# Third attention of a small vision tower: the value sums of images 8 to 15 spread over the first four pairs

## The edit

Groups 0 and 1 now use banks 2 and 3 instead of 0 and 2, and groups 2 and 3 use banks 2 and 3 again. The 64 matmuls of groups 2 and 3 no longer stand in one block ahead of the pairs: in pairs 0 to 3, one image (8 matmuls) is summed ahead of the next pair's scores and one behind them. ScalarE copies group 2 after the exponentials of pair 2 and group 3 after those of pair 4. TensorE waits for a group's copy at the even pair that first needs it, and ahead of reusing its bank. The wait for the copied keys inside the helper falls away; the one ahead of its first call stays.

```diff
-VALUE_BANKS = (0, 2, 1, 3)
+VALUE_BANKS = (2, 3, 2, 3)
...
-            for b in range(4):
-                if b == 2:
-                    exponentials(2, 0)
+            def last_values_copied(b):
+
                 act_e.wait_ge(s_vps, 4 + b + 1)
...
-            for p in range(1, PAIRS - 1):
+            for b in range(2):
+                last_values_copied(b)
+            for p in range(PAIRS - 1):
                 exponentials(2, p)
-                if p in (2, 3):
-                    bias_in_stream(p - 2)
+                if p in (2, 4):
+                    last_values_copied(2 + (p - 2) // 2)
+                if p in (3, 5):
+                    bias_in_stream((p - 3) // 2)
...
-            def last_value_sums(b):
-
-                pe.wait_ge(s_kev, b + 1)
-                for i in range(4):
+            def last_value_sums(b, images=range(4)):
+
+                if b >= 2:
+                    pe.wait_ge(s_v, 4 + b - 1)
+                for i in images:
...
-                ins.then_inc(s_vps, 1)
+                if images[-1] == 3:
+                    ins.then_inc(s_vps, 1)
...
                 scores(2, 0)
-                last_value_sums(2)
-                last_value_sums(3)
                 for p in range(PAIRS):
                     if p + 2 < PAIRS:
                         row_scores(p + 2)
                     if p in (PAIRS - 3, PAIRS - 2):
+                        pe.wait_ge(s_v, 4 + p - 2)
                         pe.wait_ge(s_wcen, 2)
                         pe.wait_ge(s_on, 2 * PAIRS + PAIRS // 2)
                         centred_projection(0, p - (PAIRS - 3), False)
+                    if p < 4:
+                        last_value_sums(2 + p // 2, (2 * (p % 2),))
                     if p + 1 < PAIRS:
                         scores(2, p + 1)
-                    if p == 0:
-                        pe.wait_ge(s_v, 8)
+                    if p < 4:
+                        last_value_sums(2 + p // 2, (2 * (p % 2) + 1,))
+                    if p % 2 == 0:
+                        pe.wait_ge(s_v, 4 + p // 2 + 1)
                     weighted_values(p)
```

## The program it belongs to

```python
def _L1_attn_ref(x, qkv_w, qkv_b, out_w, out_b):
    EMBED = 256
    HEADS = 16
    HEAD_DIM = EMBED // HEADS
    b, n, _ = x.shape
    qkv = (jnp.einsum('bne,fe->bnf', x, qkv_w) + qkv_b).reshape(b, n, 3, HEADS, HEAD_DIM)
    q, k, v = (qkv[:, :, 0], qkv[:, :, 1], qkv[:, :, 2])
    scores = jnp.einsum('bnhd,bmhd->bhnm', q, k) / jnp.sqrt(jnp.float32(HEAD_DIM))
    attn = jax.nn.softmax(scores, axis=-1)
    out = jnp.einsum('bhnm,bmhd->bnhd', attn, v).reshape(b, n, EMBED)
    return jnp.einsum('bne,fe->bnf', out, out_w) + out_b
h = h + _L1_attn_ref(_layernorm(h, axis=-1), L1_attn_qkv_w, L1_attn_qkv_b, L1_attn_out_w, L1_attn_out_b)
```

## The kernel as it stood

| what | value |
| --- | --- |
| time, median of 3 runs | 364.17 us (363.68 to 365.55) |
| the profiled execution's own time | 365.47 us |
| its span in the profile | 363.6 us |
| TensorE (PE) busy | 344.2 us, 95% of the span |
| VectorE / ScalarE / GpSimd busy | 233.5 / 196.1 / 137.5 us |
| TensorE's share of the chain that ended last | 76% |
| mean granted TensorE clock | 0.994 |

### Its profile

How to read it: one execution, slowest core, us unless ns; L and a number is a source line. 1 busy time by engine, 2 the same in 40 slices (tenths; PEclk the granted TensorE clock), 3 DMA queues, 4 the chain that set the end, 5 groups by cost and what they waited for, 6 DMA issues and landing times.

```text
span 363.6 us, 9925 instructions
## 1 busy us (share of the span) xinstructions
PE 344.2 (95%) x3935; PEld 295.8 (81%) x3935; DVE 233.5 (64%) x512; ACT 196.1 (54%) x392; POOL 137.5 (38%) x145
## 2 busy tenths in 40 slices
PE   7999899898988999999999999999999999999994
PEld 6856667686657989999999999999999678676653
DVE  4656788897859466555555555555557464666687
ACT  5267943786464344445445444544543786425772
POOL 0046761472250256555666544444440002341000
PEclk9999999999989999999999999999999999999999
DMA  8930000000560244454444455444500000000001
GB/s 289 399 148 1 3 5 31 1 4 4 170 179 2 57 139 135 156 154 143 127 137 142 139 153 153 126 140 138 147 19 2 0 0 4 4 6 2 3 0 67
DMA packets 14865, 32.08 MB, mean 88 GB/s; under 512 B 2480, under 2 KB 4464, under 8 KB 14576
## 3 DMA queue, kind: packets, MB, share of 16 engines
q1 hardware_dynamic: 13328, 30.48, 26.6%
q10 hardware_dynamic: 1504, 1.13, 0.9%
HBM read 30.91 MB, written 0.69 MB: 87 GB/s over the span
## 4 chain that ended last, share of the span: by engine, by line
PE 76%; DVE 9%; ACT 8%; issue 2%; DMA 2%; ACTq 1%; SPq 1%; POOL 1%; DVEq 0%
PE psum L1271 76%; DMA km<-in_experts 2%; ACT L584 1%; DVE xn L901 1%; ACT region L855 1%; ACTq L563 1%; DVE km L1197 1%; ACT ah L744 1%; ACT region L679 1%; SPq L390 1%; DVE nt L898 1%; DVE nt L896 1%; ACT e L691 1%; ACT sq L597 1%; DVE rt L1126 1%
## 5 line engine op out<-in xcount | busy, mean ns | idle before, releaser
L1271 PE MATMUL psum<-xh,split_all 128*128 128x296 f32 x544 | 122.1, 299 | 0.0
L501 POOL TENSOR_TENSOR split_all<-km,split_all 128x768 fp32r<-128x768 f32 x34 | 62.6, 1844 | 81.3 <-ACT split_all L723 81.3
L1271 PEld LDWEIGHTS psum<-xh,split_all 128*128 128x128 f32 x544 | 91.6, 188 | 0.1
L1271 PE MATMUL psum<-xl,split_all 128*128 128x296 f32 (+1 forms) x288 | 85.4, 301 | 0.3 <-POOL xl L544 0.3
L744 ACT ACTIVATE ah<-rt 128x296 fp32r<-128x296 f32 x64 | 28.9, 452 | 72.7 <-DVE rt L1126 65.9
L1271 PEld LDWEIGHTS psum<-xl,split_all 128*128 128x128 f32 (+1 forms) x288 | 53.3, 187 | 1.2 <-issue 0.5
L1271 PE MATMUL psum<-ah,split_all 128*128 128x296 f32 x272 | 48.7, 300 | 1.7 <-ACT ah L744 1.6
L1128 DVE TENSOR_TENSOR al<-rt,ah 128x296 fp32r<-128x296 f32 x60 | 28.1, 468 | 31.0 <-ACT ah L744 31.0
L1123 DVE TENSOR_TENSOR rb<-psum,wb 128x296 f32<-128x296 f32 x60 | 28.0, 466 | 25.3 <-ACT psum L742 25.3
L1271 PEld LDWEIGHTS psum<-ah,split_all 128*128 128x128 f32 x272 | 40.6, 188 | 2.7 <-ACT ah L744 2.1
L1126 DVE TENSOR_TENSOR rt<-rb,psum 128x296 f32<-128x296 f32 x60 | 27.8, 463 | 4.8
(11 more groups left out here) (225 smaller groups left out, 578.6 us busy)
## 6 DMA issues: line engine op xcount, KB each, us to landing
km<-in_experts SPq DMA_DIRECT2D x34, 384.0 KB, 4.1
wb<-weights SPq DMA_DIRECT2D x32, 296.0 KB, 3.8
w_sb<-in_w SPq DMA_DIRECT2D x2, 1024.0 KB, 8.5
region<-in_x SPq DMA_DIRECT2D x6, 296.0 KB, 4.8
region<-in_w_lin ACTq DMA_DIRECT2D x6, 128.0 KB, 5.2
qkv_sb<-in_qkv_w SPq DMA_DIRECT2D x1, 768.0 KB, 4.8
cst<-in_consts SPq DMA_DIRECT2D x1, 502.5 KB, 7.1
out<-x SPq DMA_DIRECT2D x2, 148.0 KB, 1.8
```

Of the source, the lines that this page charges most:

```text
L501: nc.gpsimd.tensor_tensor(wl[i], ring[i], wh[i].bitcast(f32), ALU.subtract)\
L1271: return nc.tensor.matmul(out_, lhsT, rhs, start=start, stop=stop, skip_group_check=True)
```

## A guess before measuring

The prediction took TensorE's own work to set the pace in the third attention. From 364.17 us, -0.8 for closed gaps and +0.15 for changes of operand shape gave 363.5 us, between 362.4 and 364.9.

## Timing with the edit

Change in run time: -0.33%.

The changed kernel takes 363.09 us (median of 20 runs, 361.48 to 363.91), against 364.53 us before (20 runs). The ratio is 0.9967 with a 95% interval of 0.9953 to 0.9982: about 1.2 us less, somewhere between 0.7 and 1.7 us (the two medians alone lie 1.44 us apart). It is a real gain, and less than 0.5%.

The account below looks back on a forecast made before the run.

Parts of the forecast that it names:

- Moved work is no gain by itself: Third attention: 64 matmuls, 3.65 us, are moved as eight pieces of 0.46 us each; TensorE's own work stays as it is.
- The new waits are covered: Third attention: the new waits should be covered, and ScalarE's extra copy fits in a pair of about 3 us.
- the margin of GpSimd's diagonals: Diagonals end at 312.27, 0.28 us ahead of the scores that need them; a piece ahead of the scores widens that.
- The gaps: Three TensorE stretches marked "issue", 1.15 us in all, read as instruction supply falling behind; perhaps two close, about -0.8 us.
- The price of a piece: Third attention: eight more changes of operand shape, taken for 0.02 us each or 0.15 us in all.
- The way named as the strongest to a slower kernel: Each piece drains the array, 0.2 us, 1.6 us in all; gaps only move: 365.8 us; slower by over 0.5%: chance 0.07.

## Looking back

### Why the prediction was right, and where its terms were off

The forecast was 363.5 us, between 362.4 and 364.9; 363.09 us was measured. The way was right, and the nearness of the number is in part luck, as two of its terms missed by about as much against each other.

**The main cause.** TensorE works through the pairs of the third attention faster than its instructions arrive. In the kernel before, a pair without a gap is 106 matmuls with their weight loads in 2.47 us, and TensorE stood idle three times, about 126 matmuls apart, which cost 1.76 us in all. Spreading 64 slower value matmuls over pairs 0 to 3 gives 122 matmuls in 3.65 us there, and the trace has no such gap from the first scores to the last exponentials. That is the gain: the stretch from the first scores to the last weighted values fell from 25.30 to 24.42 us, the kernel from 364.53 to 363.09 us (ratio 0.9967). With the 64 matmuls put back in one block and every other edit kept, the gaps came back and the kernel took 364.36 us, ratio 1.0001. With ten extra matmuls in each of pairs 1 to 4 of the kernel before, the gaps went too, and 4.8 us of added work lengthened the stretch by 3.05 us. These runs show that the gaps go when the stream is slowed and that the gain goes with them. That they are instruction supply is read from their distance, 126 or 127 matmuls in all three traces that have gaps (the kernel before, the block put back, four extra matmuls a pair), and from the start of a transfer on the instruction queue 2.2 to 2.5 us ahead of the end of every one of them.

**Moved work is no gain by itself: right, but it did not stay the same.** The forecast held that TensorE sets the pace, that the 3.65 us of the block are moved and not saved, and that TensorE's own work stays as it is, eight pieces of 0.46 us. Nothing was saved by the move: TensorE's busy time went from 344.2 to 343.9 us in the whole kernel. But in the stretch it rose from 24.06 to 24.33 us, as the pieces cost more than the block (below).

**The new waits are covered: right.** Between the first scores and the last exponentials the chain of the changed kernel holds nothing but TensorE. The extra copies on ScalarE and the new waits for them show nowhere in it. The forecast also held that the margin of GpSimd's diagonals, 0.28 us for pair 2, would widen: it was 2.0 us (done at 307.01, scores at 309.05).

**The gaps: right mechanism, size too small.** The forecast read 1.15 us from the marks "issue", took it for instruction supply, and expected two of three gaps to close, -0.8 us. All three closed. They had cost 1.76 us: a mark covers only the time behind the drawn end of the last matmul, and a pair with a gap was 0.5 to 0.7 us longer than one without. The size also changes from trace to trace: the same order of TensorE's work, with the block put back, took 25.82 us where the kernel before took 25.30.

**The price of a piece: the step that failed.** The forecast took 0.02 us for each of the eight new changes of operand shape, 0.15 us in all, and gave no row for it. A piece of 8 matmuls took 0.59 us where 8 of the block took 0.46, so the eight cost 1.07 us. With both images of a pair in one piece of 16, a piece took 1.02 us: 0.16 us is paid once a piece, and the stretch fell to 23.81 us, though the whole time, 363.09 us, shows nothing of it. The way named as the strongest to a slower kernel (each piece drains the array, 0.2 us a piece, 1.6 us in all, and the gaps only move elsewhere) gave no row for its price either, but had it nearly right; it fell because the gaps did not move elsewhere. The Trainium skill, "TensorEngine Tiling (Array Packing)", section Key Properties, says that changing the tiling mode drains TensorE; the trace agrees so far as a price of 0.16 us a piece goes, but no run here shows a drain as such.

**The sum.** Two misses offset each other, which is luck: about 1 us too little for the gaps and 0.9 us too little for the pieces. The forecast change of -0.65 us (to 363.5 us) stands beside -0.88 us in the traced stretch and -1.2 us in the times.

**Left open.** The supply's own mechanism was not taken apart. Gap ends lie 3.4 to 4.0 us apart, and no run changed the supply itself, with the matmuls left as they are. The longest such distance, 4.02 us with the block put back, comes from a transfer that started 1.7 us behind the last gap's end and not 1.2. Why it started late, no run shows.

### What to carry to other kernels

A busy TensorE can still be short of instructions: where "issue" gaps come back every 120 to 130 short matmuls, mixing in longer ones that have to run anyway hides them, as long as the mix is slow enough. Per 126 matmuls the gaps stayed here at 3.3 us (four extra matmuls a pair) and were gone at 3.6 us (one piece of 16 a pair) and above. Read the cost of such a gap from the distance between equal points of two rounds, not from the mark. When a block is cut up, price each piece for its change of shape (0.16 us here) and cut no finer than the gaps need.

### What the runs showed of the hardware

- Where TensorE ran dry, gap ends lay 126 or 127 matmuls, each with its weight load, and 3.4 to 4.0 us apart; I read this as the pace of the instruction supply. Pairs of 106 matmuls in 2.47 us and of 110 in 2.90 us had gaps; four pairs in a row of 122 matmuls in 3.65 us or in 3.49 us had none, and neither had the one pair of 106 in 2.47 us behind them. The Trainium skill, "Runtime: NRT & Kernel Launch", section Instruction fetch mechanics, says that instructions come in blocks of 16 KiB, 256 of them, fetched while the current block runs. The distance between gaps, 252 to 254 matmuls and loads, agrees with that. It also says that this fetch is hidden, because the sequencer dispatches more slowly than the memory fills; here three fetches in a row were not hidden, and 1.76 us of idle time show it.
- A filler of four matmuls of 296 columns cost 0.43 us a pair, 0.11 us each, though each of them is drawn longer in the timeline; where it fell short of closing the gaps, it was paid almost in full (25.30 to 26.93 us for 1.72 us of filler).
